# Layer 0's pairs cut into six chunks of 128 rows and one of 40, the 40 stacked three times for one f32r pass, and their staging reordered

## What was changed

The 780 pairs are cut anew: chunks 0 to 5 fill up to 128 rows (the rows behind 117 hold pairs of a fourth copy of x0), and the last chunk (`LAST`) holds 40 pairs, whose two factors are loaded by eight DMAs of 10 rows each. From quad 4 on, the last chunk's products are split into hi and lo on ScalarE and VectorE, stacked by two DMAs with hi a second time as 120 rows (`z_stack`), and multiplied by weights stacked likewise (`w0_stack`) in one f32r matmul, placed at (3, 2) where the last of the sums stood. For quads 1 to 3 the last chunk is an f32 matmul as before. From quad 3 on GpSimd multiplies the last chunk at (1, 0), ahead of chunks 4 and 5. The shifted rows of chunk 1 signal a semaphore of their own, GpSimd's multiplications for quad 2 are mixed with its gathers, quad 2's rows are turned after (0, 1) and kept after (0, 3), both (0, 7) before, and for the first two quads the hi and lo of x1 are made one group sooner, with the sum over d after.

```diff
-CHUNKS = -(-SHIFTS // SPC)
 REP = SPC * F
-XROWS = REP + CHUNKS - 1
+XROWS = P
+
+
+
+STEP = 6
+CHUNKS = STEP + 1
+LAST = STEP
+EXTRA, EXTRA_CHUNKS = 21, 4
+RUN = 10
+RUNS = [(11, 29), (11, 30), (11, 31), (11, 32)]
+LEFT_ROWS = RUN * len(RUNS)
...
-MULTIPLIED_IN = {(0, 0): [2], (0, 1): [3], (1, 0): [4], (1, 1): [5], (2, 0): [6]}
+MULTIPLIED_IN = {(0, 0): [2], (0, 1): [3], (1, 0): [LAST], (1, 1): [4], (2, 0): [5]}
...
-SUMMED_AFTER = {(0, 2): 0, (0, 5): 1, (0, 8): 2, (1, 1): 3, (1, 8): 4, (2, 8): 5, (3, 2): 6}
-THIRD_SUMMED_AFTER = {(0, 4): 0, (0, 7): 1, (0, 9): 2, (1, 2): 3, (1, 8): 4, (2, 8): 5, (3, 2): 6}
+SUMMED_AFTER = {(0, 2): 0, (0, 8): 1, (1, 1): 2, (1, 8): 3, (2, 5): 4, (3, 0): 5, (3, 2): LAST}
+FOURTH_SUMMED_AFTER = {(0, 4): 0, (0, 7): 1, (0, 9): 2, (1, 2): 3, (1, 8): LAST, (2, 8): 4, (3, 2): 5}
 SECOND_SUMMED_AFTER = {(1, 9): 0, (2, 1): 1, (2, 3): 2, (2, 5): 3, (2, 7): 4, (3, 0): 5, (3, 2): 6}
 
+
+
+STACKED_FROM = 4
+SPLIT_LAST_AFTER = (1, 9)
+
+
+def multiplied(q):
+
+    return [0, 1, 2, 3, LAST, 4, 5] if q >= 3 else list(range(CHUNKS))
+
+
+def summed(q):
+    return multiplied(q) if q == 3 else list(range(CHUNKS))
...
-NEXT_TURNED_AFTER, NEXT_KEPT_AFTER = (0, 7), (0, 7)
+NEXT_TURNED_AFTER, NEXT_KEPT_AFTER = [(0, 7), (0, 1)], [(0, 7), (0, 3)]
...
 def chunk_rows(c):
-    return F * sum(c + CHUNKS * a < SHIFTS for a in range(SPC))
+    return LEFT_ROWS if c == LAST else P - c if c < EXTRA_CHUNKS else REP
+
+
+def window_parts(c):
+
+    n = chunk_rows(c)
+    return [(0, REP)] + ([(REP, n)] if n > REP else [])
+
+
+
+WINDOWS = sum(len(window_parts(c)) for c in range(2, LAST))
+
+
+def share_parts():
+
+    return [(F * a, F * (a + 1), -STEP * a % F) for a in range(SPC)] + [(REP, P, EXTRA)]
...
+        left = g_hi[0:LEFT_ROWS, 1, :].bitcast(F32)
+        z_low = g_hi[0:LEFT_ROWS, 2, :]
+        z_stack = g_hi[0:3 * LEFT_ROWS, 0, :]
+        w0_stack = sb("w0_stack", [3 * LEFT_ROWS, H], F32R)
+        w0_low = sb("w0_low", [LEFT_ROWS, H], F32R)
...
             def share_rows(q, landed):
 
                 wait(sp, z_made, CHUNKS * q)
-                for a in range(SPC):
-                    at = -CHUNKS * a % F
-                    sp.dma_start(xa[F * a:F * (a + 1), :], x0[at:at + F, q % 2, :]).then_inc(landed, 16)
+                for a, b, at in share_parts():
+                    sp.dma_start(xa[a:b, :], x0[at:at + b - a, q % 2, :]).then_inc(landed, 16)
+
+            def load_runs(q, landed):
+
+                if q - 1 >= STACKED_FROM:
+                    sp.wait_ge(z_lo_made, q - STACKED_FROM)
+                else:
+                    sp.wait_ge(z_used, CHUNKS * (q - 1) + summed(q - 1).index(LAST) + 1)
+                for n, (l, r) in enumerate(RUNS):
+                    at = slice(RUN * n, RUN * (n + 1))
+                    sp.dma_start(left[at, :], x0[l:l + RUN, q % 2, :]).then_inc(landed, 16)
+                    sp.dma_start(bz[at, LAST, :], x0[r:r + RUN, q % 2, :]).then_inc(landed, 16)
+
+            def stack(q):
+
+                sp.wait_ge(z_lo_made, q - STACKED_FROM + 1)
+                sp.dma_start(z_stack[LEFT_ROWS:2 * LEFT_ROWS, :].bitcast(F32),
+                             z_stack[0:LEFT_ROWS, :].bitcast(F32)).then_inc(z_stacked, 16)
+                sp.dma_start(z_stack[2 * LEFT_ROWS:, :].bitcast(F32), z_low.bitcast(F32)).then_inc(z_stacked, 16)
 
             def cut_window(q, c, landed):
-                wait(sp, z_used, CHUNKS * (q - 1) + c + 1)
-                n = chunk_rows(c)
-                sp.dma_start(bz[0:n, c, :], x0[c:c + n, q % 2, :]).then_inc(landed, 16)
+                wait(sp, z_used, CHUNKS * (q - 1) + summed(q - 1).index(c) + 1)
+                for a, b in window_parts(c):
+                    sp.dma_start(bz[a:b, c, :], x0[c + a:c + b, q % 2, :]).then_inc(landed, 16)
...
             for q in range(1, QUADS):
                 sp.wait_ge(x0_made, q + 1)
                 share_rows(q, shared[q % 2])
-                for c in range(1, CHUNKS):
+                cut_window(q, 1, first_cut[q % 2])
+                for c in range(2, LAST):
                     cut_window(q, c, cut[q % 2])
+                load_runs(q, runs_ld[q % 2])
                 if q + 1 < QUADS:
                     lay_out(q + 1)
+                if q == 3:
+                    sp.wait_ge(w0_lo_made, 1)
+                    sp.dma_start(w0_stack[LEFT_ROWS:2 * LEFT_ROWS, :].bitcast(F32), w0_low[:].bitcast(F32)).then_inc(w0_stacked, 16)
+                    sp.dma_start(w0_stack[2 * LEFT_ROWS:, :].bitcast(F32),
+                                 w0_stack[0:LEFT_ROWS, :].bitcast(F32)).then_inc(w0_stacked, 16)
+                if q >= STACKED_FROM:
+                    stack(q)
...
             def multiply(q, c):
                 if c == 0:
-                    wait(pool, shared[q % 2], 16 * SPC * ((q + 1) // 2))
+                    wait(pool, shared[q % 2], 16 * (SPC + 1) * ((q + 1) // 2))
                     wait(pool, z_used, CHUNKS * (q - 1) + 1)
                 if c == 1:
-                    wait(pool, cut[q % 2], 16 * (CHUNKS - 1) * ((q + 1) // 2))
+                    wait(pool, first_cut[q % 2], 16 * len(window_parts(1)) * ((q + 1) // 2))
+                if c == 2:
+                    wait(pool, cut[q % 2], 16 * WINDOWS * ((q + 1) // 2))
+                if c == LAST:
+                    wait(pool, runs_ld[q % 2], 16 * 2 * len(RUNS) * ((q + 1) // 2))
                 r = chunk_rows(c)
                 window = bz[0:r, c, :] if c else x0[0:r, q % 2, :]
-                nc.gpsimd.tensor_tensor(bz[0:r, c, :], window, xa[0:r, :], ALU.mult).then_inc(z_made, 1)
+                nc.gpsimd.tensor_tensor(bz[0:r, c, :], window, left if c == LAST else xa[0:r, :], ALU.mult).then_inc(z_made, 1)
...
+            for g in range(4, 8):
                 gather_behind(3, g)
+            multiply(2, 0)
+            for g in range(8, GATHERS):
+                gather_behind(3, g)
...
+            multiply(2, 1)
+            multiply(2, 2)
             make_index(4)
             for g in range(3):
                 gather_behind(4, g)
-            for c in range(CHUNKS):
-                multiply(2, c)
+                multiply(2, 3 + g)
+            multiply(2, 6)
...
+            def split_last(q):
+
+                act.wait_ge(z_made, CHUNKS * q + multiplied(q).index(LAST) + 1)
+                if q > STACKED_FROM:
+                    act.wait_ge(z_used, CHUNKS * q)
+                nc.scalar.copy(z_stack[0:LEFT_ROWS, :], bz[0:LEFT_ROWS, LAST, :]).then_inc(z_hi_made, 1)
...
+                    if (q, ti, g) == (1, 0, 4):
+                        nc.scalar.copy(w0_stack[0:LEFT_ROWS, :], w0t[0:LEFT_ROWS, LAST, :]).then_inc(w0_hi_made, 1)
+                    if STACKED_FROM <= q + 1 < QUADS and (ti, g) == SPLIT_LAST_AFTER:
+                        split_last(q + 1)
                     if g == 6 and ti == 1 and q + 1 < QUADS:
                         keep_xt(q + 1)
-                    if g == 4 and ti == 3 and q + 1 < QUADS:
+                    if g == (3 if q < FREE_QUADS else 4) and ti == 3 and q + 1 < QUADS:
...
-                    if q < FREE_QUADS and (ti, g) == NEXT_KEPT_AFTER:
+                    if q < FREE_QUADS and (ti, g) == NEXT_KEPT_AFTER[q]:
...
+            dve.wait_ge(first_moved, 3)
+            nc.vector.tensor_tensor(bz[:, 5, 0:P], ps_y[:, 2, 0:P], xa[:, 0:P], ALU.mult).then_inc(first_z, 1)
+            dve.wait_ge(first_moved, 4)
+            nc.vector.tensor_copy(bz[0:LEFT_ROWS, LAST, 0:P], ps_y[0:LEFT_ROWS, 3, P:2 * P]).then_inc(first_right, 1)
+            dve.wait_ge(first_right, 1)
+            nc.vector.tensor_tensor(bz[0:LEFT_ROWS, LAST, 0:P], ps_y[0:LEFT_ROWS, 3, 0:P], bz[0:LEFT_ROWS, LAST, 0:P],
+                                    ALU.mult).then_inc(first_z, 1)
...
+                if ti == 3 and q < FREE_QUADS:
+                    split_x1(q + 1)
...
-                if ti == 3 and q + 1 < QUADS:
+                if ti == 3 and FREE_QUADS <= q < QUADS - 1:
...
+                if ti == 3 and q < FREE_QUADS:
+                    sum_x1(q + 1)
+                if T == QT:
+                    dve.wait_ge(w0_hi_made, 1)
+                    nc.vector.tensor_tensor(w0_low[:], w0t[0:LEFT_ROWS, LAST, :], w0_stack[0:LEFT_ROWS, :].bitcast(F32),
+                                            ALU.subtract).then_inc(w0_lo_made, 1)
+                if ti == SPLIT_LAST_AFTER[0] and STACKED_FROM <= q + 1 < QUADS:
+                    n = q + 1 - STACKED_FROM
+                    dve.wait_ge(z_hi_made, n + 1)
+
+                    wait(dve, z_stacked, 32 * n)
+                    nc.vector.tensor_tensor(z_low, bz[0:LEFT_ROWS, LAST, :], z_stack[0:LEFT_ROWS, :].bitcast(F32),
+                                            ALU.subtract).then_inc(z_lo_made, 1)
...
-                pe.wait_ge(z_made, CHUNKS * q + c + 1)
-                nc.tensor.matmul(ps_x1[:], w0t[0:r, c, :], bz[0:r, c, :], start=c == 0,
-                                 stop=c == CHUNKS - 1).then_inc(z_used, 1)
```

(126 more changed lines are left out.)

8 lines of the change are left out of this document (3 added, 5 removed).

## The program it belongs to

```python
def _cin_layer(X0, Xi, W, b):
    H = W.shape[0]
    F0_, Fi = (X0.shape[1], Xi.shape[1])
    Wr = W.reshape(H, F0_, Fi)
    return jnp.einsum('hjk,bjd,bkd->bhd', Wr, X0, Xi) + b[None, :, None]
...
# e: (512, 39, 16); W0 (128, 39*39), W1 and W2 (128, 39*128)
z = _L0_rec_ref(e, W0, b0, W1, b1, W2, b2)   # the three layers, each summed over d
h = jnp.concatenate([z, dense_ctx], axis=1)
h = jnp.maximum(h @ W_top1 + b_top1, 0.0)
h = jnp.maximum(h @ W_top2 + b_top2, 0.0)
y = h @ W_top3
```

## Baseline

| | |
|---|---|
| median of 3 runs | 683.18 us (682.54 to 685.11) |
| profiled execution: its time, its span | 683.97 us, 682.1 us |
| TensorE (PE) busy | 660.8 us, 97% |
| ScalarE (ACT) busy | 567.9 us, 83% |
| VectorE (DVE) busy | 512.7 us, 75% |
| GpSimd (POOL) busy | 443.2 us, 65% |

### Its profile

The page is one execution under the profiler, slowest core; times in us unless marked ns, Lnnn a source line. Parts: engine busy times, 40 slices in busy tenths (PEclk is TensorE's granted clock), DMA queues, the critical chain, the costliest instruction groups (busy, mean ns, idle before and its releaser), DMA issues.

```text
span 682.1 us, 10404 instructions
## 1 busy us (share of the span) xinstructions
PE 660.8 (97%) x2702; PEld 487.7 (72%) x2702; DVE 512.7 (75%) x984; ACT 567.9 (83%) x1997; POOL 443.2 (65%) x437
## 2 busy tenths in 40 slices
PE   4899989999999999999999999999999999999998
PEld 4666766677777777777777777777777777776683
DVE  5586977687787778777777787787778777888680
ACT  3686968798888888898988889888989898998672
POOL 6667473887778877778787777887878555333000
PEclk9999999999999999999999999999999999999999
DMA  6231143231523333333312212131313140005200
GB/s 211 77 98 8 33 95 106 38 98 9 159 35 110 85 94 99 68 98 68 99 6 82 24 39 64 14 90 5 98 6 98 5 146 30 0 1 188 112 1 1
DMA packets 107533, 46.04 MB, mean 67 GB/s; under 512 B 80897, under 2 KB 92941, under 8 KB 107474
## 3 DMA queue, kind: packets, MB, share of 16 engines
q1 hardware_dynamic: 101427, 42.82, 23.9%
q0 software_dynamic: 5120, 1.29, 2.1%
q10 hardware_dynamic: 927, 1.26, 0.7%
HBM read 13.81 MB, written 5.24 MB: 28 GB/s over the span
## 4 chain that ended last, share of the span: by engine, by line
PE 85%; POOL 3%; ACT 3%; issue 3%; DMA 2%; DVE 2%; SPq 1%; DVEq 0%; ACTq 0%; POOLq 0%
PE ps_y L986 19%; PE ps_y L988 19%; PE ps_y L987 19%; PE ps_x L901 13%; PE ps_g L1003 4%; ACT prod L606 2%; POOL rows L399 2%; PE ps_tr L870 2%; DMA room<-room 2%; PE ps_y L1048 1%; PE ps_y L1047 1%; PE ps_y L1049 1%; POOL room L423 1%; PE ps_y L1061 1%; PE ps_y L997 1%
## 5 line engine op out<-in xcount | busy, mean ns | idle before, releaser
L606 ACT ACTIVATE prod<-ps_y,xt 128x128 f32<-128x128 f32 x1792 | 494.8, 432 | 74.5 <-PE ps_y L988 66.5
L986 PE MATMUL ps_y<-w_hi,x_hi 128*128 128x512 f32 (+1 forms) x640 | 312.4, 488 | 5.5 <-DVE prod L797 2.7
L988 PE MATMUL ps_y<-w_hi,x_lo 128*128 128x512 f32 (+1 forms) x640 | 249.0, 389 | 0.0
L987 PE MATMUL ps_y<-w_lo,x_hi 128*128 128x512 f32 (+1 forms) x640 | 248.9, 389 | 0.0
L428 POOL TENSOR_TENSOR prod<-prod 128x512 f32<-128x512 f32 x112 | 144.5, 1290 | 100.2 <-ACT prod L606 98.5
L797 DVE SCALAR_TENSOR_TENSOR prod<-ps_y,xt,prod 128x128 f32<-128x128 f32 x576 | 165.1, 344 | 50.0 <-PE ps_y L988 49.7
L399 POOL DMA_INDIRECT rows<-in_table,index x160 | 153.7, 961 | 54.2 <-issue 27.8
L804 DVE TENSOR_REDUCE prod<-prod 128x128 f32<-128x1536 f32 (+1 forms) x64 | 120.6, 1884 | 62.7 <-ACT prod L606 62.7
L986 PEld LDWEIGHTS ps_y<-w_hi,x_hi 128*128 128x128 f32 x640 | 120.5, 188 | 58.6 <-issue 24.5
L987 PEld LDWEIGHTS ps_y<-w_lo,x_hi 128*128 128x128 f32 x640 | 120.7, 189 | 48.5 <-issue 25.0
L423 POOL TENSOR_TENSOR room<-room 117x512 f32<-117x512 f32 (+1 forms) x105 | 135.2, 1291 | 19.6 <-DMA room<-room 19.5
(11 more groups left out here) (120 smaller groups left out, 322.8 us busy)
## 6 DMA issues: line engine op xcount, KB each, us to landing
room<-room SPq DMA_DIRECT2D x75, 234.0 KB
room<-room SPq DMA_DIRECT2D x45, 78.0 KB
emb_room<-rows SPq DMA_DIRECT2D x168, 5.0 KB
rows<-in_table,index POOLq DMA_INDIRECT x160
w_hi_dram<-g_all SPq DMA_DIRECT2D x5, 512.0 KB, 4.3
w_lo_dram<-g_all SPq DMA_DIRECT2D x5, 512.0 KB, 5.2
room<-room SPq DMA_DIRECT2D x15, 156.0 KB
g_all<-in_L_rec_W SPq DMA_DIRECT2D x9, 256.0 KB, 6.5
```

The source lines that it names most:

```text
L606: ins = nc.scalar.activation(prod[:, SLOT[k] + m // 2, :, m % 2], ps_y[:, g % YBANKS, m * H:(m + 1) * H], ACT.Copy, scale=xt[:, q % 2, ti, ...
L986: nc.tensor.matmul(y, hi, w1_hi[:, cols], start=True, stop=False)
L987: nc.tensor.matmul(y, hi, w1_lo[:, cols], start=False, stop=False)
L988: nc.tensor.matmul(y, lo, w1_hi[:, cols], start=False, stop=True).then_inc(y_made, 1)
```

## Forecast, written ahead of the run

TensorE was taken to bound the kernel where the change acts: 683.2 - 7.5 (stacked pass) - 1.5 (quads 1 and 2) + 0.6 (head) = 674.8 us, range 671.5 to 678.5, chance 0.88 faster.

## Measured

Slower: a run takes 0.67% more time than it did.

The changed kernel takes 688.27 us (median of 10, 685.96 to 690.32), against 683.2 us (median of 10) for the kernel before: ratio 1.0067, 95% interval 1.0051 to 1.0084. It is 5 us slower, where 8.4 us less had been forecast.

What follows compares the result with a forecast made beforehand.

Steps and rivals of the forecast that it cites:

- the price of the extra work on ScalarE and VectorE: Per quad with the stacked pass: one more ScalarE copy and one more VectorE subtraction, taken as free since both have slack.
- the gain in quads 1 and 2: TensorE's idle time behind VectorE's sums (2.7 us) and GpSimd's products (2.5 us): some 1.5 of 5.2 us taken back.
- the head: Chain to the first x1: two more small matmuls and two more VectorE steps, +0.6 us.
- The saving of the stacked pass: Last chunk, quads 4 to 15: 0.24 us as one f32r pass against 0.86, 0.62 less per quad, 7.5 us in all.
- the chunks filled up to 128 rows: Layer 0's chunks: the seven stay seven, so their taller rows cost nothing.
- SyncE's eleven more copies in a quad: 20 copies a quad instead of 9, 8.4 us more of SyncE, delaying the laying out of quad 2's rows.
- The strongest way to a slower time: SyncE's queue makes TensorE wait 0.8 us in each of fifteen quads, 12 us, giving 686.8 us; slower had chance 0.03.

## Looking back

### Why the prediction was wrong

The forecast was 674.8 us, 8.4 us less than the 683.2 of before; measured were 688.3. Two steps failed, the price of the extra work on ScalarE and VectorE and the gain in quads 1 and 2; one saving was missed, and one term, the head, was too small.

**The main cause: in nearly every quad with the stacked pass, TensorE waits for bd.** The prediction said that ScalarE's extra copy and VectorE's extra subtraction would cost nothing, since both engines have slack (ScalarE is busy 89% in these stretches). It looked at how much work was added, and not at what stands behind it in the engine's order. The subtraction stood between VectorE's sums and bd, a product by which VectorE empties the PSUM bank into which TensorE then turns the next rows. It had first to wait 1.27 us for ScalarE's copy, which stands behind ScalarE's last group of the tile; bd then ended too late, and TensorE, the engine without slack, waited in eleven of the twelve quads (in the last quad no more rows are turned). With bd made ahead of the subtraction and nothing else changed, the kernel took 678.9 us in place of 688.3, 1.33% less against the kernel before on the same chip; the time from one quad to the next fell from 37.41 to 36.70 us at 230 to 270 us, where it had been 37.64 before. This one order in VectorE's queue turned a gain into a loss.

**The saving of the stacked pass was right in size.** The forecast was 0.62 us in each of 12 quads, 7.5 us. The f32r pass takes 0.24 us from start to start, where an f32 chunk of the kernel before took 0.86. With the pass undone the kernel took 692.2 us, so it was worth having even with its wait. Undoing it costs more than 0.62 us in a quad, 1.04 against the kernel with bd first (37.74 and 36.70); 0.91 of that is the pass itself, since an f32 chunk of 40 rows takes 1.15 us and not 0.86. The prediction left that price out for quads 1 to 3 as well. That the chunks filled up to 128 rows cost nothing was right: their matmuls take 595 ns in the mean, those of 117 rows 592.

**A saving was missed.** The gathered rows are now turned as 128 columns, not 123, and the four transposes take 0.39 us from start to start and not 0.70. With the pass that makes 0.93 us in a quad, and the time of a quad without the wait is 0.94 under that of before (37.64 - 36.70). The prediction gave the rounder shape no gain of its own.

**The second loss: quads 1 and 2 were forecast 1.5 us shorter, and by quad 3's x1 the changed kernel is 9.1 us late, 2.9 of them from the time up to quad 1's.** (x1 is the result of layer 0, which layer 1 waits for; the times are those at which ScalarE takes it.) The two old waits did shrink, by 0.6 and 2.1 us; what was missed is a new one. The prediction named SyncE's eleven more copies in a quad as 8.4 us of its time, and yet let the gain stand. (From quad 4 on the two copies that stack the products come on top, so it is 22 copies in a quad there and not 20.) In fact quad 3's rows reach TensorE 3.41 us after it has come to them. Behind that idle time TensorE was granted 1.2 GHz, half of 2.4, for 10.2 us. The prediction had no term for the clock. Half of 10.2 us is 5.1, an estimate of what the clock took from TensorE; the kernel got back less. With this wait filled with transposes of the identity the clock stayed at 1.00, and the time fell by 0.4%, 2.6 us, as two later waits of TensorE, for VectorE's sums and for GpSimd's product, grew from 0.19 and 0.16 us to 1.40 and 0.83. The Trainium skill, "TensorE: Matmul & The Clock Gate", section "HAM oscillation — how this bites in real kernels", describes such a course: waits for data put the engine back to half clock, and the loss is half of the throttled time; the trace agrees in the fall, with 10.2 us at 0.50, but the run with the wait filled gave back about half of the 5.1 us. With six of SyncE's eight small copies taken from quad 2 the wait fell to 1.8 us and the time by 0.6%, and a wait of 1.8 us at one of quad 3's chunks came in; the rest of the delay stands in GpSimd's order. Turning quad 3's rows five groups of layer 1 later moved the wait, 6.15 us at 128 us, and gained nothing.

**The head cost more than 0.6 us.** In the head, too, the last chunk's eight small copies come late: their issues end at 37.1 us, TensorE waits 1.96 us for the chunk, until 39.4 us, and 3.4 us at half clock follow. Quad 1's x1 is there 2.9 us later than in the kernel before (71.27 and 68.42 us). With two copies in place of eight the wait is gone, the clock stays full, quad 1's x1 is there at 69.45 us, and the time is 0.3% less. The Trainium skill, "DMA: Bandwidth & Descriptors", section "Issuing engines are not separate DMA queues", says that spreading issues over engines saves only the sequencer's time to issue, usually small beside the transfer. Here that time was not small: the eight copies are issued 0.76 us apart, 6.0 us in all, and VectorE starts on what they brought 1.6 us after the last issue has ended (37.13 to 38.75 us). A second issuing engine was not tried.

**The sum.** Against the changed kernel, the wait for bd is worth 9.1 us, quad 2's small copies 4.0, the head's 2.2. Taken together, by a sum that was not run, they would bring 688.3 to 673.0 us. That this lies near the forecast is in part luck: the sum holds the gain of the transposes, which was not forecast, and the twelve quads with the stacked pass gained 10.6 us with bd first (433.68 us in place of the 444.24 of before) and not 7.5. The strongest way to a slower time had been named with the right suspect, SyncE's queue, and a time of 686.8; but it had put 0.8 us of wait in every quad on it, where the wait in nearly every stacked quad came from VectorE's order, and SyncE's showed only in the first quads.

What stays open: how the delay of 9.1 us at quad 3 divides between SyncE's queue, GpSimd's order and the clock, since the runs overlap, and the stretches at half clock in the head change from one execution to the next.

### What to carry to other kernels

When a helper operation moves to an engine with slack, look at what stands right behind it in that engine's order and who waits for that: slack of the engine is no protection for the next thing in its queue. Put what the busiest engine waits for first, and the new work after it. Count DMA issues as well as bytes: eight copies of 10 rows held the issuing queue for 6 us here, and work behind them in the queue is late by that. A wait of 3.4 us on TensorE was followed by 10.2 us at half clock here, and keeping the clock up gave back 2.6 us, so the engine's idle time in a stretch that runs just in time is the first thing to price. Expect part of such a gain to come back as the next engine's wait.

### What was not expected of the hardware

A turning of 128 x 128 is much shorter than one of 123 columns. The groups of weight loads of the turning from 210 to 300 us, first the kernel before and then the kernel with bd made ahead of the subtraction:

```profile
L870 PEld LDWEIGHTS ps_tr<-ident,emb_room 128*123 128x123 f32 x12 | 3.0, 311 | 0.1
```

```profile
L1008 PEld LDWEIGHTS ps_tr<-ident,emb_room 128*128 128x128 f32 x12 | 1.9, 203 | 0.2
```

311 ns for 123 columns, 203 ns for 128. Why the shape makes this difference stays open. The other surprise is what a wait costs: 0.46 us of idle time in the records were 0.71 us of a quad's time, since the idle time is counted from the modelled end of the last matmul (0.39 us after its start, where the next can start after 0.23), and the four transposes behind it took 0.48 us and not 0.39.
